# Second mixture's last 18 whole tiles become ten whole and nine half tiles, and batches 5 to 7 are fetched last

## The edit

The last table's 18 whole tiles become 19 tiles: six whole, seven half, one whole, two half, three whole. The program places an expert's last rows in a half tile where 128 rows are enough, and splits a whole tile into two halves where a count of half tiles is left over. From the last table on, the ring of loads has five buffers in place of three. All tiles are scattered; the matmuls of the last two tiles onto the last batch, their matrices and the zeroing of the last batch's rows are gone. `most_begun_by(b)` says how many tiles of each kind must be done before batch b may be fetched: batches 0 to 2 after tile 32, batches 3 and 4 after tile 34, batches 5 to 7 after the last tile, number 39. All fetches now follow all loads in the program of SyncE. VectorE's additions begin at tile 37 in place of 34, two steps a tile.

```diff
+    SURE = full_tiles(BATCH - 1)
+    UNITS_LEFT1 = (TOP * TOKENS - SURE * TS + EXPERTS * (P - 1)) // P
+    HALVES_LEFT1 = EXPERTS + 1 if (UNITS_LEFT1 - EXPERTS) % 2 else EXPERTS
+    WHOLES_LEFT1 = (UNITS_LEFT1 - HALVES_LEFT1) // 2
+
+    def most_begun_by(b):
+
+        if b + 1 >= BATCH - 1:
+            return EXPERTS + WHOLES_LEFT1
+        behind_it = BATCH - 2 - b
+        unfinished = max(n for n in range(EXPERTS + 1)
+                         if n * (TS - 2) + min((EXPERTS - n) * SEQ, TOP * SEQ) * behind_it >= TOP * SEQ * behind_it)
+        return max(unfinished, (TOP * (b + 1) * SEQ + EXPERTS * (TS - 1)) // TS - SURE)
+
+    GROUP0, GROUP1 = most_begun_by(2), most_begun_by(4) - most_begun_by(2)
+    LAST_KINDS1 = [0] * GROUP0 + [1] * (GROUP0 + GROUP1) + [0] * GROUP1 + [1] * (HALVES_LEFT1 - GROUP0 - GROUP1) + [0] * (WHOLES_LEFT1 - GROUP0 - GROUP1)
+    HALVES1 = [0] * SURE + LAST_KINDS1
+    NTS[1] = len(HALVES1)
+    LAST1 = len(LAST_KINDS1)
+    assert LAST_KINDS1.count(1) == HALVES_LEFT1 and LAST_KINDS1.count(0) == WHOLES_LEFT1
...
-        return c % RING[0] if c < NTS[0] else (c - NTS[0]) % RING[1]
+        if c < NTS[0]:
+            return c % RING[0]
+        n = c - NTS[0]
+        return n % RING[1] if n < SURE else (n - SURE) % RING[0]
...
-        return max(TABLES[1][-1][0] + EXPERTS, (TOP * (b + 1) * SEQ + EXPERTS * (TS - 1)) // TS)
-
-    DIRECT = NTS[1] - 2
-    assert done_after(BATCH - 2) <= DIRECT
+        n = most_begun_by(b)
+        if n > min(HALVES_LEFT1, WHOLES_LEFT1):
+            return NTS[1]
+        return SURE + 1 + max([k for k in range(LAST1) if LAST_KINDS1[k] == kind][n - 1] for kind in range(2))
+
+    def put_by(n):
+
+        return 16 * sum(1 if half(1, m) else R for m in range(n % YRING, n + 1, YRING))
...
-    FETCH_AT, COMBINE_AT = 34, 34
+    COMBINE_AT = NTS[1] - 3
...
-            for k in range(TOP):
-                sp.dma_start(batch_rows(y_rows, k * BATCH + BATCH - 1),
-                             causal[:, 0:P].rearrange("p (o d) -> p o d", o=1).broadcast_to([P, QT, D])).then_inc(rows_zeroed, 16)
...
-                        sp.wait_ge(y_put[j], R * stored(last_in_place(j, min(done_after(b), DIRECT))))
+                        sp.wait_ge(y_put[j], put_by(last_in_place(j, done_after(b))))
                 for k in range(TOP):
                     sp.dma_start(ye[b][k], batch_rows(y_rows, k * BATCH + b)).then_inc(ye_loaded[b], 16)
 
             for n in range(RING[1], NTS[1]):
                 load_tile(1, n)
-                if n >= FETCH_AT:
-                    fetch_results(n - FETCH_AT)
-            for b in range(NTS[1] - FETCH_AT, BATCH):
+            for b in range(BATCH):
...
-                for r in range(R):
+                for r in range(1 if half(1, n) else R):
                     pool.indirect_dma_start(
                         out=y_rows[:, :], out_offset=bass.IndirectOffsetOnAxis(ap=y_tok[n % YRING][:, r:r + 1], axis=0),
...
-            pool.wait_ge(rows_zeroed, 16 * TOP)
-            for n in range(DIRECT):
+            for n in range(NTS[1]):
                 put_results(n)
-                if n == LAST_PUT_AT + 6:
-                    pool.wait_ge(z_ready, STEPS)
-                    pool.iota(last_token, pattern=[[1, SEQ]], base=TOKENS - SEQ, channel_multiplier=0,
-                              allow_small_or_imprecise_dtypes=True).then_inc(last_numbered, 1)
...
+            def kinds_left():
+
+                dve.scalar_tensor_tensor(out=is_full[:, :], in0=facts[:, 2:3], scalar=float(P + 1), in1=todo[:, :], op0=ALU.is_ge, op1=ALU.mult)
+                dve.tensor_copy(end_facts[:, 0, :], facts[:, :])
+                dve.tensor_scalar(end_facts[:, 1, 0:1], facts[:, 0:1], float(P), None, ALU.add)
+                dve.tensor_copy(end_facts[:, 1, 1:2], facts[:, 1:2])
+                dve.tensor_copy(end_i[1][:, :], next_row[:, :])
+                step = mark(dve.scalar_tensor_tensor(out=there[:, :], in0=facts[:, 2:3], scalar=1.0, in1=todo[:, :], op0=ALU.is_ge, op1=ALU.mult))
+                yield
...
+            def order_last(source):
+
+                dve.wait_ge(order_ps, len(TABLES[1]))
+                dve.wait_ge(last_numbered, 4)
+                step = mark(dve.tensor_copy(rank2[:, :], source[:, 0:2]))
+                yield
+                after(step)
+                step = mark(dve.tensor_scalar(over[:, :], rank2[:, 0:1], -2.0, float(2 * WHOLES_LEFT1 + HALVES_LEFT1 - 1), ALU.mult, ALU.add))
+                for i in range(3):
+                    dve.tensor_scalar(hits[:, i, 0:LAST1], full_no1[:, :], rank2[:, 0:1], last_facts[:, 0, i:i + 1], ALU.is_equal, ALU.mult)
+                yield
+                after(step)
+                step = mark(dve.scalar_tensor_tensor(out=half_at[:, :], in0=rank2[:, 1:2], scalar=over[:, 0:1], in1=kinds[:, 1:2],
+                                                     op0=ALU.subtract, op1=ALU.mult))
+                yield
+                after(step)
+                step = mark(dve.tensor_tensor(half_at[:, :], half_at[:, :], over[:, :], ALU.add))
+                yield
+                after(step)
+                step = mark(dve.tensor_scalar(over[:, :], over[:, :], 1.0, None, ALU.subtract))
+                yield
+                after(step)
+                for i in range(3):
+                    dve.tensor_scalar(halved_hits[:, 0, i, :], half_no1[:, :], half_at[:, 0:1], last_facts[:, 1, i:i + 1], ALU.is_equal, ALU.mult)
+                    ins = dve.tensor_scalar(halved_hits[:, 1, i, :], half_no1[:, :], over[:, 0:1], last_facts[:, 2, i:i + 1], ALU.is_equal, ALU.mult)
+                    if i == 2:
+                        ins.then_inc(hits_ready, 1)
+                    yield
...
-                elif n >= DIRECT:
-                    dve.tensor_copy(token[:, :], row[:, :, TOK].bitcast(i32)).then_inc(row_taken, 1)
-                    dve.wait_ge(row_taken, c + 1)
...
-            def hold(n):
-
-                if n == DIRECT:
-                    dve.wait_ge(last_numbered, 1)
-                for r in range(R):
-                    ins = dve.tensor_scalar(holds[n - DIRECT][r], last_token, token[:, r:r + 1], None, ALU.is_equal)
-                    if r + 1 == R:
-                        ins.then_inc(hold_ready, 1)
-                    yield
...
-                    if combining and n + 1 != DIRECT + 1:
-                        go_on(work)
+                    if combining:
+                        go_on(work, 2)
                     elif pace > 1:
                         go_on(work, pace)
                     go_on(among)
-                    if f == 1 and n + 1 >= DIRECT and n + 1 < NTS[1]:
-                        holding = hold(n + 1)
-                        finish(holding)
...
-                if b == BATCH - 1:
-                    dve.wait_ge(direct_ps, 1)
-                    link(dve.tensor_tensor(batch_of(b), batch_of(b), AUX.rearrange("p (t d) -> p t d", t=QT), ALU.add))
-                    yield
...
+                table = dst[:, 8:8 + 3 * LAST1].rearrange("p (i n) -> p i n", i=3)
+                pe.matmul(table, ones[:, :], hits[:, :, 0:LAST1], start=True, stop=False)
+                pe.matmul(table, ones[:, :], halved_hits[:, 0, :, :], start=False, stop=False)
+                pe.matmul(table, ones[:, :], halved_hits[:, 1, :, :], start=False, stop=True).then_inc(facts_ps, 1)
...
-            def add_directly(n):
-
-                pe.wait_ge(hold_ready, n - DIRECT + 1)
-                pe.wait_ge(y_ready, FIRST[1] + n + 1)
-                for r in range(R):
-                    for t in range(QT):
-                        ins = pe.matmul(AUX[:, t * D:(t + 1) * D], holds[n - DIRECT][r][:, t * P:(t + 1) * P], y_sb[n % YRING][:, r, :],
-                                        start=(n == DIRECT and r == 0 and t == 0), stop=(n + 1 == NTS[1] and r + 1 == R), skip_group_check=True)
-                if n + 1 == NTS[1]:
-                    ins.then_inc(direct_ps, 1)
```

More of the change, by code:

```diff
@@ L82, in macaron_block_kernel @@
     LANDED = {0: 2, EARLY: SEEN[0], **{EARLY + whole_by(b - 1): b for b in SEEN[1:]}, EARLY + ORDERED: BATCH}
+    SURE = full_tiles(BATCH - 1)
[15 more added lines that the diff above has]
+    assert LAST_KINDS1.count(1) == HALVES_LEFT1 and LAST_KINDS1.count(0) == WHOLES_LEFT1
     def half(f, n):
-        return f == 0 and HALVES[n] == 1
+        return (HALVES, HALVES1)[f][n] == 1
     def halved(c):
-        return c < NTS[0] and HALVES[c] == 1
+        return half(0, c) if c < NTS[0] else half(1, c - NTS[0])
     def side(f, n):
@@ L106, in splits @@
     def splits(c):
-        return sum(not half(0, n) for n in range(min(c, NTS[0]))) + max(0, c - NTS[0])
+        return sum(not halved(b) for b in range(c))
     UNITS = [(0, range(0, 2)), (0, range(2, 5)), (0, range(5, BATCH)), *((1, range(b, b + 1)) for b in range(BATCH))]
@@ L215, in macaron_block_kernel @@
         assert HIDDEN == SEQ
-        last_token = inv_bc[0].rearrange("p q t -> p (q t)")
```

(116 more changed lines are left out.)

8 lines of the change are left out of this document (removed).

## The computation

```python
def _L0_ffn_ref(x, Wr, br, W1, b1, W2, b2):
    weights, top_idx, mask = _router(x, Wr, br, top_k=2)
    out = jnp.zeros_like(x)
    for e in range(num_experts):                     # 8
        h = jax.nn.relu(jnp.einsum('bsd,dh->bsh', x, W1[e]) + b1[e])   # 128 -> 512
        y = jnp.einsum('bsh,hd->bsd', h, W2[e]) + b2[e]                # 512 -> 128
        w = weights[:, :, e] * mask[:, :, e].astype(x.dtype)
        out = out + y * w[:, :, None]
    return out
x = L0_attn_x
x = x + 0.5 * _L0_ffn_ref(_layernorm(x), ...)
x = x + _L0_attn_ref(_layernorm(x), W_Q, W_K, W_V, W_O)
x = x + 0.5 * _L0_ffn_ref(_layernorm(x), ...)
```

## Baseline

| what | value |
|---|---|
| time, median of 3 (lowest, highest) | 977.59 us (977.22, 978.08) |
| the profiled execution's own time | 977.69 us |
| its span on the core | 975.9 us |
| mean granted TensorE clock | 0.995 |
| TensorE matmul busy | 943.2 us, 97% of the span |
| VectorE, ScalarE, GpSimd busy | 789.3, 724.2, 283.3 us |
| bytes moved in the last three 40ths of the span | 174, 226, 212 GB/s |

### Profiler output for the unedited kernel

How to read it: one execution, slowest core, us unless ns; L and a number is a source line. 1 busy time by engine, 2 the same in 40 slices (tenths; PEclk the granted TensorE clock), 3 DMA queues, 4 the chain that set the end, 5 groups by cost and what they waited for, 6 DMA issues and landing times.

```text
span 975.9 us, 24471 instructions
## 1 busy us (share of the span) xinstructions
PE 943.2 (97%) x7675; PEld 802.9 (82%) x7675; DVE 789.3 (81%) x3077; ACT 724.2 (74%) x2044; POOL 283.3 (29%) x326
## 2 busy tenths in 40 slices
PE   7799999899999999999999999999999999999996
PEld 6699999678787877878787887878787777999996
DVE  7868878688697789789789879879878987776667
ACT  3587767587878777787868777777878777787883
POOL 5777003322021012212221312210100202567553
PEclk9899999999999999999999999999999999999999
DMA  9678565221121121121122122211111123557577
GB/s 256 184 226 259 164 182 155 62 48 34 40 39 34 23 44 41 41 45 40 46 39 46 39 48 36 49 37 29 46 29 34 41 57 103 147 158 208 174 226 212
DMA packets 93695, 90.83 MB, mean 93 GB/s; under 512 B 30272, under 2 KB 69344, under 8 KB 93568
## 3 DMA queue, kind: packets, MB, share of 16 engines
q1 hardware_dynamic: 80496, 68.65, 25.4%
q0 software_dynamic: 8512, 18.50, 7.4%
q10 hardware_dynamic: 4560, 2.12, 0.8%
HBM read 64.75 MB, written 24.48 MB: 91 GB/s over the span
## 4 chain that ended last, share of the span: by engine, by line
PE 85%; DVE 6%; ACT 3%; DMA 3%; issue 2%; SPq 1%; POOL 0%; POOLq 0%; ACTq 0%; DVEq 0%
PE psum L2288 14%; PE psum L2277 14%; PE psum L2234 13%; PE psum L2126 10%; PE psum L2077 7%; PE psum L2078 7%; PE psum L2079 7%; PE psum L2296 7%; PE psum L2089 2%; PE psum L2099 2%; PE psum L1990 1%; ACT arena L979 1%; ACT arena L858 1%; PE psum L1983 1%; DVE y_sb L1623 0%
## 5 line engine op out<-in xcount | busy, mean ns | idle before, releaser
L979 ACT ACTIVATE arena<-arena,neg_max 128x512 f32<-128x512 f32 (+3 forms) x512 | 281.1, 556 | 1.6 <-DVE neg_max L1742 1.6
L1742 DVE CUSTOM_DVE_ANT_0 arena<-psum,causal 128x512 f32<-128x512 f32 (+3 forms) x512 | 217.4, 484 | 3.0 <-PE psum L2234 3.0
L987 ACT ACTIVATE arena<-psum 128x512 f32<-128x512 f32 x192 | 107.8, 596 | 141.0 <-PE psum L2277 141.0
L2288 PE MATMUL psum<-arena 128*64 128x512 f32 (+3 forms) x1024 | 152.0, 439 | 0.7 <-DVE arena L1755 0.7
L922 ACT ACTIVATE arena<-psum,b_t 128x256 f32<-128x256 f32 (+1 forms) x332 | 123.2, 453 | 38.4 <-PE psum L2079 32.8
L2277 PE MATMUL psum<-ident,arena 128*128 128x128 f32 x1280 | 150.5, 273 | 1.1 <-ACT arena L979 0.7
L2126 PE MATMUL psum<-w_sb,arena 128*128 x1192 | 146.6, 275 | 0.0
L741 POOL DMA_INDIRECT arena<-y_tiles,y_at x64 | 60.8, 950 | 292.8 <-PE psum L2234 207.2
L2277 PEld LDWEIGHTS psum<-ident,arena 128*128 128x128 f32 x1280 | 141.9, 141 | 1.7 <-ACT arena L979 1.1
L2126 PEld LDWEIGHTS psum<-w_sb,arena 128*128 128x128 f32 x1192 | 140.5, 192 | 0.0
L2288 PEld LDWEIGHTS psum<-arena 128*64 128x64 f32 x1024 | 68.0, 136 | 83.9 <-issue 74.0
(11 more groups left out here) (311 smaller groups left out, 1933.4 us busy)
## 6 DMA issues: line engine op xcount, KB each, us to landing
w_raw<-in_L_ffn_W_dram SPq DMA_DIRECT2D x66, 256.0 KB
arena<-inv_dram SPq DMA_DIRECT2D x128, 128.0 KB, 3.0
xg<-x_slots SPq DMA_DIRECT2D x55, 144.0 KB
arena<-in_L_ffn_W_dram SPq DMA_DIRECT2D x17, 256.0 KB
arena<-y_rows SPq DMA_DIRECT2D x16, 256.0 KB, 4.5
y_tiles<-y_sb SPq DMA_DIRECT2D x27, 128.0 KB, 2.0
x_slots<-blank SPq DMA_DIRECT2D x18, 144.0 KB
out_dram<-xs ACTq DMA_DIRECT2D x8, 256.0 KB, 3.6
```

The source lines that it names most:

```text
L979: ins = act.activation(prob_tile(i, h, t), prob_tile(i, h, t), ACT.Exp, scale=-1.0, bias=neg_max[i % 2][:, h, t:t + 1], accum_out=row_sum[ ...
L987: act.activation(four_turned(g), turned_bank(i, g), ACT.Copy).then_inc(pt_act, 1)
L1742: ins = dve.tensor_tensor_reduce(out=prob_tile(i, h, t), in0=score_tile(t, h), in1=causal[:, SEQ - (t + 1) * P:SEQ], scale=-1.0, scalar=-2 ...
L2288: ins = pe.matmul(RING_C[m, k * P:SEQ], v_sb[i // V_PAIRS % 2][:, k, col:col + DH], probs_t[:, h * 10 * P + PT_COL[k]:h * 10 * P + PT_COL[ ...
```

## A guess before measuring

TensorE was taken to bound the second mixture where the change acts. Half tiles saving about 7.5 us and a tail longer by about 8 us summed to about +0.5 us: 978.0 us predicted, range 974.0 to 982.0.

## Timing with the edit

New time over old: 1.0016, so close to no change.

| | before | changed |
|---|---|---|
| time, median | 977.59 us (31 runs) | 979.62 us (31 runs) |
| ratio, 95% interval | | 1.0016 (1.0009 to 1.0024) |
| profiled execution's own time | 977.69 us | 977.21 us |
| its span | 975.9 us | 975.5 us |
| TensorE, VectorE, ScalarE busy | 943.2, 789.3, 724.2 us | 930.7, 782.2, 715.6 us |

The change costs 0.16%, about 1.6 us. The medians lie 2.0 us apart. One of the 31 executions of the changed kernel was a slow one of 3913.54 us, which the ratio leaves out; the other 30 took 976.86 to 981.99 us. The profiled execution of the changed kernel is one of its quick ones, 2.4 us under its median. So the traces show the two large terms exactly, and a small rest only in part.

What follows compares the result with a forecast made beforehand.

Steps and rivals of the forecast that it cites:

- The half tiles: Second mixture on TensorE: eight whole tiles (27.5 us) go, nine halves at 1.89 us come; 8 us saved, perhaps 7.
- the 2.4 us for the returns: TensorE waiting for split weights at two returns from half to whole tiles, about 1.2 us each.
- The bias on ScalarE: ScalarE's bias step might slow a half tile, making the saving perhaps 7 us instead of 8.
- The tail: From the last result to the end of the span: 18 to 18.5 us instead of 10.2.
- six transfers: Fetch of batches 5, 6 and 7 after the last tile: six transfers instead of two, 8.5 us.
- the end: The last additions and the store, after the last fetch: 4.2 us.
- two scatters and a landing of 4.4 us: After the last result, two puts and a landing of about 4.4 us make some 5.5 to 6 us.
- That the transfers might overlap well: Batches 5 and 6 overlap, puts land in 3 us: tail 15 us, near 974.5 us; faster by over 0.2%: chance 0.29.
- The stall ahead of tile 21: Stays as it is: tile 21's load still waits for the blank rows on the same slot.

Runs made afterwards that it cites:

- a second series: The changed kernel timed again with no edit, against the kernel before: 978.89 us against 978.45 us, ratio 1.0003 (0.9989 to 1.0016).

## Review

### Why the prediction was right

The forecast was 978.0 us with a range of 974.0 to 982.0, and a time within 0.2% of before as the likeliest. Measured were 979.62 us and a ratio of 1.0016. The main cause of the outcome is an exchange of two nearly equal terms: half tiles save 9.7 us of TensorE's time, and a tail that is 7.7 us longer gives most of it back; a later and sometimes slower tile 21 takes the rest and a little more.

**The half tiles.** The forecast was 27.5 us less nine half tiles at 1.89 us less 2.4 us for two returns to whole tiles, 7 to 8 us in all. The pace was right to the hundredth (1.90 us). With all else of the change kept and all tiles whole, the stretch from tile 22 to the last result took 64.25 us; with half tiles it took 54.5 us, so 9.7 us, and the kernel was 8.8 us slower in time. The step that was mis-sized is the 2.4 us for the returns: 27.5 less nine times 1.89 is 10.5, so the changes of kind cost 0.8 us together. I had taken a return from the first mixture, where one shows 0.71 us of idle TensorE; here the only one that shows idle time shows 0.27 us. The forecast had such a wait end with the split weights; both rows name `xn_lo` instead, the low part of the tile's own rows that VectorE makes.

**The bias on ScalarE.** The forecast feared that a half tile would be slower for it. It was not: ScalarE weighs the bias in 0.42 us for each, and the starts stay 1.90 us apart.

**The tail.** The forecast was 18 to 18.5 us in place of 10.2; it was 17.9 us in the profiled execution and 17.6 in another. Two of its pieces were right: 7.95 us for six transfers (forecast 8.5) and 4.2 us for the end. The third, 5.5 us from the last result to the last landing (forecast 5.5 to 6), was right by luck. The forecast made it of two scatters and a landing of 4.4 us, which leaves 1.1 to 1.6 us ahead of the landing. Measured were 3.1 us until the last scatter started and 2.38 us for it to land. The first is set by GpSimd, which issues six scatters of 1.26 us in a row behind three results that come 1.9 us apart. With the last two tiles of the kernel before scattered and their matmuls onto the last batch left out, the time rose by 3.8 us and the tail by 3 us. The other 4.5 us of the longer tail are the fetch of three batches after the last tile in place of one (3.8 us) and GpSimd's row of scatters.

**That the transfers might overlap well.** This was named as the way to a tail of 15 us, together with scatters that land in 3 us. The last scatter did land in 2.4 us, and the tail was still 17.9 us. In these runs the end is bounded by bytes. With batches 5 and 6 fetched early, the last fetch fell from 7.95 to 4.1 us, but the last scatter, sharing the DMA engines with them and with stores of finished batches at 347 GB/s, landed in 5.55 us in place of 2.38, and only 0.7 us was won. With the fetches of these two batches left out altogether both were short, and the kernel took 975.15 us, 2.7 us less than before. The kernel before paid for other transfers in its own way: its last scatter took 4.43 us to land, beside four stores of finished batches that were issued from 961.94 to 965.24 us. The Trainium skill, "DMA: Bandwidth & Descriptors", section "Anatomy of one DMA — SWDGE (gpsimd) path", puts the fixed part of a transfer from GpSimd's queue at about 2 us, most of it the receipt from memory. The traces agree as long as the DMA engines are not full (2.2 to 2.9 us from issue to landing at a busy share of 0.35 to 0.90), and the 5.55 us at a share of 1.05 show how much more it can be.

**The stall ahead of tile 21.** The forecast said that it stays as it is, since its load waits for the blank rows on the same slot. The dependence was right, the length was not, and this step of the prediction failed. From the second mixture's first transposes to the start of tile 21 it was 85.6 and 85.8 us with the old tables, and 86.5 to 87.7 us in five executions with the new ones. A first part is the table itself: it is made with three matmuls in place of one. The chain of the changed kernel has the two further ones (L2101, L2102) and the landing of the last blank transfer:

```profile
880.00 0.22 PE psum L2101 x2
880.22 0.22 PE psum L2102 x2
...
893.72 3.52 DMA x_slots<-blank
```

The chain of the kernel before has that landing so:

```profile
892.66 3.08 DMA x_slots<-blank
```

The weight load ahead of the blank transfers starts 75.10 us after the first transposes before (812.22 us) and 75.54 us after the change (813.04 us). Of these 0.44 us, 0.24 are left when the last blank transfer is issued; in the five executions with the new tables it is issued 0.2 to 0.5 us later than before. The larger part is the landing of that transfer: 3.08 and 2.90 us with the old tables and 3.5 to 4.4 us with the new. Why it lands later was not found. In three of those five executions the granted clock then fell (0.62 or 0.63 from 900 to 904 us), and tile 21 took 4.8 to 4.9 us in place of 3.5. When two more blank transfers lengthened the stall of the kernel before, the clock fell to 0.50 over the same 4 us, and 0.95 us of added issue cost 3.0 us of time. The Trainium skill, "TensorE: Matmul & The Clock Gate", section "What's actually happening", has the array's clock at 1.2 GHz after idleness and 2.4 GHz when busy; the granted 0.50 behind 3.74 us of idle time is that lower level.

Added up, -9.7 for the half tiles, +7.7 for the tail, +0.8 to 2.0 for the later tile 21 and +1.4 in those executions where the clock falls give -1.2 to +1.4 us, around the small difference that was timed (+1.6 us, and +0.4 us in a second series with an interval of -1.1 to +1.6). The forecast of +0.5 us came out near partly by luck, since its errors cancel: 2 us too little for the half tiles, and nothing for the stall; within the tail, 2 us too much for the landing and 1.5 to 2 us too little for the scatters ahead of it. How often the clock falls in the timed runs cannot be seen, and the second mixture itself starts anywhere from 812.22 to 814.22 us in the eight traces, so the last microsecond of the 1.6 is argued, not shown.

### What to carry to other kernels

Work taken from the engine that bounds a kernel is worth only what its end can use: before cutting tiles, ask what order of results the old tiles guaranteed, since here smaller tiles meant that three batches instead of one had to wait for the last one. A tail of scatter, landing and fetch is priced by the scatters still to be issued and by the bytes behind the last result, and here moving transfers in front of the last scatter only moved the wait. And a stall on an engine with a granted clock should be read with the tile behind it, because it can cost itself twice.

### What the runs showed of the hardware

- The last scatter of 128 rows by GpSimd landed in 2.23 to 2.92 us in the five executions in which the DMA engines' busy share was 0.35 to 0.90 while it was on its way, and in 3.80, 4.43 and 5.55 us in the three with a share of 1.03 to 1.05 (298 to 327 GB/s).
- GpSimd issues such scatters every 1.26 us at best, 0.96 us of it busy and 0.30 us between two; with the fetches of two batches left out, two of them were busy for 1.5 us and the last one started 4.2 us after the last result.
- TensorE's granted clock fell behind idle times of 2.29, 2.66, 3.14 and 3.74 us at the same place and did not behind 1.51, 1.65, 1.95 and 2.36 us. The two middle values overlap, so the idle time of the row alone does not decide it. The fall added 1.3 to 1.4 us in three executions and 2.3 us in the one with 3.74 us.
- The stretch of tiles 22 to the last result repeats to 0.1 us between executions and kernels (64.25 to 64.30 us with whole tiles, 54.48 to 54.56 us with half ones), while the time of a whole execution of one kernel scatters by 4 to 6 us.
